# Moving the small sums of two layers and the perceptron's steps to other slabs of a block

## The edit

The halving, quartering and summing of `cur1` move from slabs 1 to 3 to slabs 8 to 10; those of `direct` from 5 to 7 to 13 to 15, its join from 10 to 19. The perceptron's three layers on TensorE move from behind slabs 3, 6 and 12 to behind 13, 16 and 19, ScalarE's steps of it with them; the even `relu0` moves from 13 to 16, and the transposes from 16 to 17. The large add with relu (`add_odd`) stays at slab 0. The first and the last block keep their order. The load of the context rows goes to the end of the load queue's block.

```diff
+STEPS = Steps(sum_cur1=8, relu0_odd=1, evacuate_1=None, relu1=9, halve_direct=13, relu0_even=16, move_dsum=17,
+              join_direct=19, mlp1=13, hidden1=15, mlp2=16, hidden2=18, mlp3=19, score=21, y_out=23,
+              transpose=17, evacuate=19, own_shift_1=None, l1_even_end=8, next_0=8, next_0_end=12, next_1=20)
-STEPS = Steps(relu0_odd=1, evacuate_1=None, halve_direct=5, move_dsum=8, join_direct=10, relu1=9, relu0_even=13,
-              transpose=16, evacuate=18, own_shift_1=None, l1_even_end=8, next_0=8, next_0_end=12, next_1=20)
+FIRST_STEPS = STEPS._replace(...)   # the old values of FIRST_STEPS
+LAST_STEPS = STEPS._replace(sum_cur1=1, halve_direct=5, move_dsum=8, join_direct=10, mlp1=3, hidden1=6, mlp2=6,
+                            hidden2=8, mlp3=12, score=14)
...
@@ sync, body: moved behind load_x(x_next, 1)
                 if context is not None:
                     pair, at = context
                     if not fixed(pair, 0):
                         sp.wait_ge(m1_done, pair)
                     sp.dma_start(feat_b[HALF:, :], ctx_t[:, bass.ds(at, PAIR)]).then_inc(context_in, 16)
@@ scalar, body
-                    if i == 6 and turn is not None:
+                    if i == steps.hidden1 and turn is not None:
                         hidden1(turn, cols)
-                    if i == 8 and turn is not None:
+                    if i == steps.hidden2 and turn is not None:
                         hidden2(turn, cols)
-                    if i == 14 and turn is not None:
+                    if i == steps.score and turn is not None:
                         score(turn, cols, at)
-                    if i == 20 and turn is not None:
+                    if i == steps.y_out and turn is not None:
                         act.wait_ge(y_stored, 16 * (turn + 1))
@@ vector, body
-                        if i == 1:
+                        if i == steps.sum_cur1:
                             halve_cur1(b - 1)
-                        if i == 2:
+                        if i == steps.sum_cur1 + 1:
                             quarter_cur1(b - 1)
-                        if i == 3:
+                        if i == steps.sum_cur1 + 2:
                             sum_cur1(b - 1, PART - at, pair if odd else pair - 1, not odd)
@@ tensor, body
-                        if i == 3:
+                        if i == steps.mlp1:
                             mlp1(turn, cols, blocks)
-                        if i == 6:
+                        if i == steps.mlp2:
                             mlp2(turn, cols)
-                        if i == 12:
+                        if i == steps.mlp3:
                             mlp3(turn, cols)
-                        if i == 18:
+                        if i == steps.y_out:
                             pe.wait_ge(y_ready, turn + 1)
```

More of the change, by code:

```diff
@@ L66 @@
 SLOTS, HIGHS, LAG = 4, 2, 2
-Steps = namedtuple("Steps", "relu0_odd evacuate_1 halve_direct move_dsum join_direct relu1 relu0_even transpose evacuate "
+Steps = namedtuple("Steps", "sum_cur1 relu0_odd evacuate_1 relu1 halve_direct relu0_even move_dsum join_direct "
+                   "mlp1 hidden1 mlp2 hidden2 mlp3 score y_out transpose evacuate "
                    "own_shift_1 l1_even_end next_0 next_0_end next_1")
-STEPS = Steps(relu0_odd=1, evacuate_1=None, halve_direct=5, move_dsum=8, join_direct=10, relu1=9, relu0_even=13,
-              transpose=16, evacuate=18, own_shift_1=None, l1_even_end=8, next_0=8, next_0_end=12, next_1=20)
-FIRST_STEPS = Steps(relu0_odd=9, evacuate_1=11, halve_direct=13, move_dsum=17, join_direct=20, relu1=12, relu0_even=21,
-                    transpose=25, evacuate=27, own_shift_1=4, l1_even_end=12, next_0=16, next_0_end=20, next_1=24)
+STEPS = Steps(sum_cur1=8, relu0_odd=1, evacuate_1=None, relu1=9, halve_direct=13, relu0_even=16, move_dsum=17,
+              join_direct=19, mlp1=13, hidden1=15, mlp2=16, hidden2=18, mlp3=19, score=21, y_out=23,
+              transpose=17, evacuate=19, own_shift_1=None, l1_even_end=8, next_0=8, next_0_end=12, next_1=20)
+FIRST_STEPS = STEPS._replace(relu0_odd=9, evacuate_1=11, halve_direct=13, move_dsum=17, join_direct=20, relu1=12,
+                             relu0_even=21, transpose=25, evacuate=27, own_shift_1=4, l1_even_end=12, next_0=16,
+                             next_0_end=20, next_1=24)
+LAST_STEPS = STEPS._replace(sum_cur1=1, halve_direct=5, move_dsum=8, join_direct=10, mlp1=3, hidden1=6, mlp2=6,
+                            hidden2=8, mlp3=12, score=14)
 def splits(slabs):
@@ L233, in steps_of @@
         def steps_of(b):
-            return FIRST_STEPS if fixed(b, 0) else STEPS
+            return FIRST_STEPS if fixed(b, 0) else LAST_STEPS if fixed(b, BLOCKS - 1) else STEPS
         block = ctx.enter_context(nc.Block())
@@ L338, in body @@
                     load_h(1)
[L339 to L343, removed]
                 if more_h:
@@ L356, in body @@
                     load_x(x_next, 1)
+                if context is not None:
+                    pair, at = context
+                    if not fixed(pair, 0):
+                        sp.wait_ge(m1_done, pair)
+                    sp.dma_start(feat_b[HALF:, :], ctx_t[:, bass.ds(at, PAIR)]).then_inc(context_in, 16)
             body(0, context=(0, 0))
```

## What the kernel has to compute

```python
def cin(x0, W0, W1):                     # x0: (2048, 39, 16)
    z0 = jnp.einsum('bid,bjd->bdij', x0, x0).reshape(B, D, F0 * F0)
    cur0 = relu(jnp.einsum('bdk,kl->bld', z0, W0))       # 128 channels
    next_h, direct0 = jnp.split(cur0, 2, axis=1)
    z1 = jnp.einsum('bid,bjd->bdij', x0, next_h).reshape(B, D, F0 * Fk)
    cur1 = relu(jnp.einsum('bdk,kl->bld', z1, W1))
    return jnp.sum(jnp.concatenate([direct0, cur1], axis=1), axis=-1)
z = cin(e, L0_rec_W0, L0_rec_W1)         # e: the gathered embeddings
h = jnp.concatenate([z, dense_ctx], axis=1)
h = jnp.maximum(h @ W_top1 + b_top1, 0.0)
h = jnp.maximum(h @ W_top2 + b_top2, 0.0)
y = h @ W_top3
```

## Where the time went without the edit

| what | value |
|---|---|
| median of three executions | 1610.68 us (1605.29 to 1610.71) |
| the profiled execution, its time / its span | 1604.09 us / 1602.3 us |
| TensorE / VectorE busy | 92% / 89% of the span |
| granted TensorE clock, mean | 0.99 |
| VectorE: `cur1` add with relu / halve / quarter / sum, mean | 1216 / 683 / 416 / 284 ns |
| VectorE: `direct` halve / quarter / sum / join, mean | 683 / 418 / 285 / 276 ns |
| TensorE, first perceptron layer, between two slabs | from 884.10 to 887.57 us |
| TensorE, an undisturbed slab with three tiles in two parts | from 843.43 to 847.35 us |
| TensorE, an undisturbed slab with two | from 826.98 to 830.94 us |
| VectorE, such a slab with two, product and `low` | from 825.65 to 829.59 us |
| storing `next_h` (even) issued, then loading `tile_h` issued | 824.33 us, 829.13 us |
| `tile_h` from issue to landing, median | 11.0 us |

### Profiler output for the unedited kernel

The page is one execution under the profiler, slowest core; times in us unless marked ns, Lnnn a source line. Parts: engine busy times, 40 slices in busy tenths (PEclk is TensorE's granted clock), DMA queues, the critical chain, the costliest instruction groups (busy, mean ns, idle before and its releaser), DMA issues.

```text
span 1602.3 us, 15424 instructions
## 1 busy us (share of the span) xinstructions
PE 1472.6 (92%) x4564; PEld 841.5 (53%) x4564; DVE 1430.1 (89%) x1096; ACT 487.8 (30%) x515; POOL 1013.9 (63%) x642
## 2 busy tenths in 40 slices
PE   0168999999999999999999999999999999999999
PEld 0034555565555555565555655555555655556555
DVE  0157999989999899999999899998999899998995
ACT  0012333333333333233333323333333332323232
POOL 7778888888888778686868868686786830000000
PEclk9979999999999999999999999999999999999999
DMA  3576878967777767676786777767766666785520
GB/s 96 111 174 158 191 173 193 219 157 171 171 170 165 186 169 167 164 169 154 173 188 171 165 169 161 179 163 174 178 162 171 154 169 160 177 201 133 118 59 0
DMA packets 113401, 255.68 MB, mean 160 GB/s; under 512 B 23862, under 2 KB 54303, under 8 KB 113346
## 3 DMA queue, kind: packets, MB, share of 16 engines
q1 hardware_dynamic: 92912, 249.68, 63.1%
q0 software_dynamic: 20416, 5.43, 4.0%
q10 hardware_dynamic: 18, 0.01, 0.0%
HBM read 236.40 MB, written 18.62 MB: 159 GB/s over the span
## 4 chain that ended last, share of the span: by engine, by line
PE 67%; DVE 18%; issue 8%; POOL 2%; DMA 2%; SPq 1%; ACT 0%; DVEq 0%; POOLq 0%; ACTq 0%
PE acc L759 39%; DVE prod L551 9%; PE acc L769 9%; PE acc L765 8%; PE acc L766 8%; DVE low L562 6%; POOL emb L370 2%; PE ps_m L793 2%; DMA shift_x<-x_dram 1%; DVE cur L608 1%; SPq L246 1%; PE ps_m L783 1%; PE ps_m L785 1%; DVE cur L613 1%; PE ps_m L800 0%
## 5 line engine op out<-in xcount | busy, mean ns | idle before, releaser
L370 POOL DMA_INDIRECT emb<-in_tbl,ids_now x624 | 1005.5, 1611 | 282.2 <-issue 187.1
L759 PE MATMUL acc<-prod,w_sb 128*128 128x512 f32 (+1 forms) x2048 | 939.5, 596 | 30.3 <-DVE prod L545 15.5
L551 DVE TENSOR_TENSOR prod<-tile_x,tile_h 128x1280 f32<-128x1280 f32 x512 | 737.3, 1483 | 59.5 <-PE acc L769 34.4
L485 ACT ACTIVATE high<-prod 128x1024 fp32r<-128x1024 f32 (+2 forms) x320 | 365.8, 1143 | 963.7 <-PE acc L769 679.7
L759 PEld LDWEIGHTS acc<-prod,w_sb 128*128 128x128 f32 (+1 forms) x2048 | 387.8, 191 | 399.5 <-issue 358.7
L562 DVE TENSOR_TENSOR low<-prod,high 128x1024 fp32r<-128x1024 f32 (+2 forms) x320 | 423.3, 1323 | 1.5 <-ACT high L485 1.5
L765 PE MATMUL acc<-high,w_high 128*128 128x512 f32 (+1 forms) x704 | 407.1, 578 | 0.0
L545 DVE TENSOR_TENSOR prod<-shift_x 117x2048 f32<-117x2048 f32 (+1 forms) x128 | 258.1, 2017 | 90.5 <-DMA shift_x<-x_dram 63.3
L766 PE MATMUL acc<-high,w_low 128*128 128x512 f32 (+1 forms) x704 | 277.5, 394 | 0.0
L769 PE MATMUL acc<-low,w_high 128*128 128x512 f32 (+1 forms) x704 | 223.5, 406 | 43.5 <-DVE low L562 42.8
L765 PEld LDWEIGHTS acc<-high,w_high 128*128 128x128 f32 (+1 forms) x704 | 133.5, 190 | 94.6 <-issue 73.1
(11 more groups left out here) (49 smaller groups left out, 188.7 us busy)
## 6 DMA issues: line engine op xcount, KB each, us to landing
tile_x<-x_dram SPq DMA_DIRECT2D x160, 512.0 KB, 8.5
shift_x<-x_dram SPq DMA_DIRECT2D x465, 156.0 KB
tile_h<-h_dram SPq DMA_DIRECT2D x128, 512.0 KB, 11.0
emb<-in_tbl,ids_now POOLq DMA_INDIRECT x624, 2.3
h_dram<-next_h SPq DMA_DIRECT2D x32, 256.0 KB, 5.6
x_dram<-emb_t SPq DMA_DIRECT2D x30, 256.0 KB, 2.5
shift_x<-x_dram SPq DMA_DIRECT2D x30, 78.0 KB
x_dram<-emb_t SPq DMA_DIRECT2D x32, 56.0 KB, 2.2
```

The lines of the kernel that those rows point to most:

```text
L370: nc.gpsimd.indirect_dma_start(out=emb[:, p, f * DIM:(f + 1) * DIM], out_offset=None, in_=tables[f], in_offset=bass.IndirectOffsetOnAxis(a ...
L485: nc.scalar.activation(high[0:rows, part, 0:slab.split, :], prod[0:rows, slot, tiles, :], ACT.Copy).then_inc(high_made, 1)
L551: last = nc.vector.tensor_tensor(prod[:, slot, :, piece:piece + PIECE], tiles[:, :, cols], h[:, u:u + 1, cols].broadcast_to([PART, XT, PIE ...
L759: last = nc.tensor.matmul(acc, w, prod[0:rows, slot, c, :], start=slab.first and c == 0, stop=slab.last and not slab.split and c == many - 1)
```

## A guess before measuring

TensorE and VectorE were taken to bound the blocks together. Blocks without the perceptron come out even, those with it gain 0.55 us; seven pairs give about +4 us, less some smaller gap: 1613 us, range 1602 to 1630.

## Measured

Change in run time: +0.28%.

The changed kernel took 1612.07 us in the median of 14 executions, the kernel before 1608.32 us in the same comparison: the ratio is 1.0028, with a 95% interval of 1.0017 to 1.0039. The change made the kernel slower by about 4 us.

A forecast was written before the change was run, and what follows sets the result against it.

The forecast's parts named there:

- The sum: Whole kernel: seven pairs of blocks, even without the perceptron and 0.55 us longer with it, give about +4 us, 0.2%.
- What bounds the kernel: All blocks: TensorE and VectorE bound them together; without the perceptron, TensorE waits for VectorE's `low` in the even half.
- The even half of a block without the perceptron: Slabs freed of `cur1` and `direct` sums: waits shorten to about 0.3, 0.8 and 0.55 us, saving about 1.65 of 3.3.
- The odd half of that block: VectorE's lead pays 1.34 us more of `direct` sums: new waits of about 0.2, 0.15, 0.8 and 0.55 us, 1.7 in all.
- That block comes out even: Block without the perceptron: about 1.65 us saved in the even half against 1.7 us of new odd-half waits.
- The block with the perceptron: Its first layer (3.47 us) no longer hides the even half's later waits, which go from about 1.3 to 1.85 us.
- The later `tile_h` load: Load queue: `next_h` stored and `tile_h` loaded about 12 us later, should still just fit; if not, slower still.
- The way to the other side: VectorE keeps its lead over the odd half, no new waits come, ending near 1602 us; chance of faster 0.18.

## Afterwards

### Why the prediction was right about the time and only half right about the cause

The forecast was 1613 us, most likely within half a per cent of before, with a sum of about 4 us of loss; the kernel took 1612.07 us, 3.75 us or 0.28% more than before. The sum is what fits. That 1613 lies so near 1612.07 is in part luck: it is only 2.3 us above the 1610.68 us that was known of the kernel before, whose median in the later comparison was 1608.32.

The main cause of the measured outcome is the smallest step of the change: the five transposes moved by one slab (one of the 24 steps of a block), from behind slab 16 to behind slab 17. Moved alone in the kernel before, they made it 3.7 us slower (ratio 1.0017, interval 1.0007 to 1.0027). Put back in the changed kernel, they brought it to 1607.17 us against 1606.51 before (1.0002, interval 0.9992 to 1.0013). Everything else in the change trades to nothing: without the transposes' move a block without the perceptron is 0.84 us shorter than before and one with it 0.83 us longer.

- What bounds the kernel. The forecast read that TensorE and VectorE share the bound, and that TensorE waits for `low`, the remainder that VectorE writes, where VectorE has extra work. That held: what differs between the kernels is waits for `low`, and work on TensorE that stands inside such a wait or behind it.
- The even half of a block without the perceptron. The forecast had its three waits fall from 0.84, 1.20 and 0.73 us to 0.3, 0.8 and 0.55, and 1.65 us saved in all. They fell to 0.25, 0.55 and 0.41, and more was saved: the low part of slab 5 comes 34.80 us into the block before (768.12 to 802.92) and 32.73 after (779.77 to 812.50), 2.07 us earlier. The mechanism held and the size was too small.
- The odd half of that block. The forecast had 1.7 us of new waits there, 0.8 and 0.55 of it at slabs 16 and 17, the two with three tiles in two parts. The first of these is real: slab 16's low part comes 4.34 us behind slab 15's, where 3.54 is unhindered. The second is not new. Slab 17's low part came 4.47 us behind slab 16's before as well, with the transposes (0.55 us) inside, and comes 4.47 us behind it in the changed kernel, where the transposes follow. VectorE takes 4.48 us for such a slab; TensorE takes 3.79 where nothing hinders it (890.67 to 894.46 us in the kernel before; the 3.92 that the forecast took as undisturbed holds a small wait, as the rows of that slab and the one ahead stand 4.47 us apart with the transposes between, against 4.34 in the block with the perceptron, 937.97 to 942.31). So the transposes were free ahead of that wait and are added now that they stand behind it. The forecast named their move nowhere; that its 0.55 us for that slab is just their length is luck.
- The step that came out otherwise: "That block comes out even". It became 0.29 us shorter. Of the 2.07 us saved, 1.24 is spent up to slab 17 (78.43 us into the block before, 77.60 after) and another 0.54 by the transposes, 1.78 in all against the forecast 1.7, so the term that was off is the saving in the even half, 1.65 us. With the transposes behind slab 16 the block is 89.63 us, 0.84 us shorter than before; behind slab 17 it is 90.18.
- The block with the perceptron. The forecast added 0.55 us, as its first layer no longer hides the even half's waits. The mechanism is right: with the perceptron moved and the sums left where they were, slab 5's low part came 4.81 us behind slab 4's, where it had stood 3.79 behind, and the block grew by 2.5 us. In the whole change it grew by 0.83. Of this 0.41 us lies at slabs 12 to 15, ahead of and around the first layer's new place, and comes from the `direct` sums there (15.77 us from slab 12's low part to slab 15's, and 15.36 with those sums put back); the forecast had put that at nothing. The other 0.42, by difference, is the even half's, somewhat under the forecast 0.55.
- The sum. The forecast had 0 and +0.55 a pair; the blocks show -0.29 and +0.83. Two errors of about 0.3 us cancelled, which is why the total fits better than its parts; this too is luck.
- The later `tile_h` load "should still just fit". It did: `next_h` was stored 11.6 us later in the block, and no product waited for `tile_h`.
- The way to the other side, by which VectorE would keep its lead over the odd half and the kernel would end near 1602 us, did not come: the odd half's waits came. Even without the transposes' move the block without the perceptron keeps 0.84 us and not 1.65, and the block with it takes that back.

How the parts add up, all with the transposes behind slab 17 (186.66 us a pair when they alone are moved): the perceptron's move (with the join of the `direct` sums and the late context load) adds 2.5 us, the `cur1` sums' move takes back 1.96, and the `direct` sums' move another 0.54, which leaves 186.66 again. The `direct` sums' move is no gain of its own: with the perceptron still behind slab 3 it added 1.1 us a pair, and only with the perceptron behind slab 13 does it save. The perceptron's move was not run with the transposes left behind slab 16.

The Trainium skill's page "Perfetto Trace Analysis", under "Optimization Strategy", says that a gap which repeats over a stretch on the engine to be saturated can mean that there are too few buffers. The trace agrees that the gaps repeat, to some hundredths of a microsecond in each block, and here the four slots limit VectorE's lead; no run here changed their number.

### What to carry to other kernels

When two engines share the bound through a short ring of buffers, issue work that does not depend on the awaited result on the waiting engine just ahead of the instruction that waits. Here five transposes were free there and cost their full length one slab later, 0.55 us in each such block. Follow each moved piece, also the smallest, to the wait that it stands before or behind, and follow a saved wait to the next place where the other engine is short: here 1.24 of 2.07 us came back there. Measure a wait by the spacing of the same rows in an undisturbed place, and test small moves one by one: that several moves together change little does not say that each does.

### What the runs showed of the hardware that was not expected

The idle bracket of TensorE (the profile's idle time in front of a row) understates a wait: with the perceptron alone moved, slab 5's low part came 4.81 us behind slab 4's against 3.79 unhindered, 1.02 us lost, and the bracket has 0.74. And the steady part of this kernel repeats to about 0.05 us a block, so differences of 0.5 us a block are read safely from one trace, while the start of an execution varies by several microseconds: block 1's add came between 213.63 and 219.10 us in the eight traces.
